# A fused graph network on one core: a new order of work, the setup inside it, and the lower halves of splits on GpSimd

## The chip, the cores and the metric

The kernel runs on one core of one Trainium2 chip. The metric is device time in microseconds for one execution; the kernel before was run three times: 2189.07, 2190.72 and 2198.83, median 2190.72. A core has TensorE (PE), VectorE (DVE), ScalarE (ACT), GpSimd (POOL) and SyncE (SP), which here issues all DMAs. The engines run their own lists of instructions in order and wait for each other by semaphores.

## The reference

For each of 8 independent graphs (1024 nodes, 128 features, a random 0/1 adjacency with some 8 neighbours per node) four layers run one behind the other, each after a layer norm with relu, each added to x:

```python
h = jnp.maximum(_layernorm(x, axis=-1), 0.0)
x = x + _L0_gnn_ref(h, adj, ...)   # attention, 4 heads of 32, masked by adj, softmax, output projection, layer norm
h = jnp.maximum(_layernorm(x, axis=-1), 0.0)
x = x + _L1_gnn_ref(h, adj, ...)   # 3 rounds: m = h @ weight[i]; aggr = A^T m; GRU cell
h = jnp.maximum(_layernorm(x, axis=-1), 0.0)
x = x + _L2_gnn_ref(adj, h, ...)   # maximum over the first 25 neighbours, then relu([x, agg] @ W + b)
h = jnp.maximum(_layernorm(x, axis=-1), 0.0)
x = x + _L3_gnn_ref(h, ..., adj, adj)   # 2 graph convolutions by mean over in-neighbours, elu
```

## The kernel before

One graph passes through five groups of stages, and two graphs are under way at once: while graph g is in attention and the GRU (`attend`, `close`, `recur`), graph g-1 is in the neighbour maximum and the convolutions (`choose`, `convolve`).

**Attention.** 32 steps per graph, one for each tile of 128 rows and each head. In a step TensorE makes the scores (`scores`), VectorE masks them and finds the row maximum (`masked`, L1237; called mask 0 to 31 here), ScalarE takes the exponential (L795), TensorE transposes (L973), ScalarE evicts (L802), and after four heads TensorE weighs the values (L987). The mask is 0 or -2^100, written by GpSimd from the raw int32 adjacency in tiles of 128x1024 (`barred_tile`, L735). Each row tile is closed by `recip`, `keep`, `scale`, `output`, `y_add`, `x_mid` and `affine_a`. Two of these need a reciprocal root, which GpSimd computes (`rstd_y` and `rstd_a`, L697 and L700). After the last row tile `max_all` (L712) takes the largest degree over all partitions on GpSimd.

**GRU.** Three layers with 16 + 16 gather matmuls (L929) and the gates (L1031). Products here are made of fp16 halves: a value is split into an upper half (ScalarE) and a lower half (value less upper half, VectorE), and both pass through TensorE. The splits: q and k (`part_low`, L1228), the state (`state_low`, L1302), the aggregate (`u_low`, from PSUM), the natural layout (`alow`: layer 0 from SBUF at L1213, later layers from PSUM at L1218), the features for the neighbour maximum (`blow`, L1213) and for the convolution (`dlow`, likewise).

**Neighbour maximum.** For each of 48 slots a one-hot matrix (`onehot`, L1392) picks one neighbour of each node by two pairs of matmuls (`pick`, L1090 and L1091) into PSUM bank G, and VectorE takes the running maximum (`max`, L1399, 96 per graph). `counts` and `count_all` (L717, a maximum over partitions on GpSimd) find whether more slots are needed; `table` on VectorE reads the answer. GpSimd also writes a second form of the adjacency (`edge1_tile`, L725) for the convolutions.

**The order.** Everything after the constants stands in a plan: `plan_of` adds each stage with its engines, a cost, the stages it needs, a due time and the PSUM banks it takes; `Plan.ordered` then takes again and again the ready stage that could start first (rounded to SLACK), of those the one due first. The result is one fixed list, and each engine emits its stages in that order. Due times come from a table of numbers (PERIOD, BEGIN, STEP, ... in the first lines). Ahead of the plan stands a stage of its own: constants are loaded, identities made, the message weights folded and split; it ends with a barrier of all engines (L583).

Of the kernel before, what the change touches and what calls it, by code (L numbers as in the profile page):

```python
# [48 lines left out]
HOP = 0.15  # L49
# [68 lines left out]
def plan_of():  # L118
# [11 lines left out]
    def normalise(w, g, due, after):  # L130

        for j in halves:
            add("dve", 1.6, (f"stats_{w}", g, j), after[j], due=due)
        add("pool", 2.1, (f"rstd_{w}", g), (f"stats_{w}", g, 1), due=due)
        add("dve", 0.15, (f"shift_{w}", g), (f"rstd_{w}", g), due=due)

    def begin(g):

        due = (g - 1) * PERIOD + BEGIN
        add("sp", 0.6, ("h_load", g), *both("ahigh", g - 1, 0), *both("alow", g - 1, 0), *both("turn_a", g - 1),  # L140
            lag=3.5, due=due)
        for t in range(2):
            add("sp", 0.6, ("raw", g, t), ("barred", g - 1, TILES - 2 + t), lag=3, due=due)
        normalise("c", g, due, [("h_load", g)] * HALVES)
        for j in halves:
            add("act", 2.0, ("affine_c", g, j), ("shift_c", g), due=due)
            add("pe", 0.6, ("turn_h", g, j), ("affine_c", g, j), due=due, turns=[(f"{g}.hxT{j}", "a", ("hx_T", g, j))])
            add("act", 0.6, ("hx_T", g, j), ("turn_h", g, j), due=due)
        for i, w in enumerate("qk"):
            for j in halves:  # L150
                add("pe", 0.9, ("project", g, i, j), ("hx_T", g, j), due=due,
                    turns=[(f"{g}.{w}{j}", "a", ("part_whole", g, i, j))])
                add("act", 0.7, ("part_whole", g, i, j), ("project", g, i, j), ("part_low", g, i - 1, j), due=due)
                add("act", 0.65, ("part_high", g, i, j), ("part_whole", g, i, j), due=due)
                add("dve", 0.7, ("part_low", g, i, j), ("part_high", g, i, j), due=due)
# [6 lines left out]
        add("pool", 2.45, ("beta", g), ("x_load", g), due=due)  # L162

    def attend(g):

        for s in range(STEPS):
            t, hd = s // HEADS, s % HEADS
            due = g * PERIOD + STEP * s
            if hd == 0:
                if t >= 2:  # L170
                    add("sp", 0.6, ("raw", g, t), ("barred", g, t - 2), lag=3, due=due)
# [1359 lines left out]
```

## Time and profile before

| what | value |
|---|---|
| profiled execution | 2202.17 us, span 2200.3 us |
| mean granted clock of TensorE | 0.925 |
| TensorE busy | 1782.9 us, 81% |
| VectorE busy | 1600.3 us, 73% |
| ScalarE busy | 1219.5 us, 55% |
| GpSimd busy | 652.9 us, 30% |
| HBM read, written | 77.08 MB, 4.19 MB |
| TensorE share of the chain that ended last | 46% |
| "issue" share of that chain | 17% |

The profiled execution took 11.5 us more than the median of the three timed ones. A row of the timeline has the start, the time, the engine, the line, the operation and in brackets how long the engine was idle before and what ended that. Busy time of TensorE is modelled at the ends of matmuls; "issue" is time in which an engine waited for nothing that the profile shows.

### The profile page before, as it was taken

How to read it: one execution, taken by the hardware profiler on the slowest of the kernel's cores; microseconds unless marked ns; L12 is line 12 of the kernel's file. 1: busy time of each engine (PE TensorE's matmuls, PEld its weight loads, DVE VectorE, ACT ScalarE, POOL GpSimd, SP SyncE). 2: the span in 40 equal slices, each digit the busy share in tenths (PEclk: the TensorE clock that was granted, in tenths of full speed). 3: DMA queues.
4: the chain of work that ended last, by engine and by line, in shares of the span. 5: the costliest groups of instructions: out<-in, count | busy, mean ns of one | idle time of the engine just before them, and what ended most of it. 6: DMA issues, size and time to landing. Idle time of an engine off the chain costs nothing.

```text
span 2200.3 us, 38139 instructions
## 1 busy us (share of the span) xinstructions
PE 1782.9 (81%) x13433; PEld 986.0 (45%) x13433; DVE 1600.3 (73%) x3395; ACT 1219.5 (55%) x2177; POOL 652.9 (30%) x496
## 2 busy tenths in 40 slices
PE   2777788896987969898798787889798987988766
PEld 1453455353543535444463444535364444634213
DVE  2554588775987669785798567887698768886883
ACT  2785677365854558446683466736585566725201
POOL 5710241017410273003720047102741047100410
PEclk7898899898998989999899899999899999999998
DMA  4500210023100231012300123002310112000200
GB/s 146 142 2 10 68 59 1 10 49 106 59 11 1 59 107 47 11 29 68 96 21 10 39 68 97 11 10 54 110 50 11 39 58 71 8 1 1 67 10 10
DMA packets 55554, 100.61 MB, mean 46 GB/s; under 512 B 4800, under 2 KB 30656, under 8 KB 55360
## 3 DMA queue, kind: packets, MB, share of 16 engines
q1 hardware_dynamic: 55360, 98.07, 15.8%
q8 instruction: 117, 1.92, 0.4%
q14 instruction: 77, 0.63, 0.1%
HBM read 77.08 MB, written 4.19 MB: 37 GB/s over the span
## 4 chain that ended last, share of the span: by engine, by line
PE 46%; DVE 18%; issue 17%; POOL 11%; ACT 3%; DMA 3%; DVEq 2%; POOLq 0%; ACTq 0%; SPq 0%
PE AB L1031 7%; PE AB L929 7%; PE G L929 5%; DVE uT L1399 5%; PE G L1090 5%; POOL edge L725 4%; POOL edge L735 4%; PE G L1091 4%; PE O L987 3%; PE AB L973 3%; DMA raw<-in_adj_dram 3%; DVE masked L1237 2%; PE AB L963 2%; DVE onehot L1392 2%; PE G L1160 1%
## 5 line engine op out<-in xcount | busy, mean ns | idle before, releaser
L1399 DVE TENSOR_TENSOR uT<-uT,G 128x512 f32<-128x512 f32 x768 | 509.2, 679 | 58.3 <-PE G L1091 57.7
L1090 PE MATMUL G<-onehot,high 128*128 128x512 f16 x776 | 310.0, 400 | 169.0 <-DVE uT L1399 131.1
L795 ACT ACTIVATE masked<-masked,negmax 128x1024 f32<-128x1024 f32 x256 | 293.7, 1147 | 123.8 <-DVE negmax L1237 122.1
L802 ACT ACTIVATE probT<-AB 128x512 f32<-128x512 f32 x512 | 297.5, 591 | 90.5 <-PE AB L973 89.7
L973 PE MATMUL AB<-ident,masked 128*128 128x128 f32 x2048 | 319.7, 283 | 28.4 <-ACT probT L802 16.8
L1091 PE MATMUL G<-onehot,low 128*128 128x512 f16 x776 | 310.7, 400 | 0.0
L973 PEld LDWEIGHTS AB<-ident,masked 128*128 128x128 f32 x2048 | 240.8, 144 | 133.2 <-ACT masked L795 60.9
L725 POOL TENSOR_SCALAR edge<-raw 128x1024 uint8<-128x1024 int32 x64 | 235.3, 3677 | 87.7 <-DMA raw<-in_adj_dram 77.3
L1237 DVE CUSTOM_DVE_ANT_0 masked<-AB,edge 128x1024 f32<-128x1024 f32 x192 | 234.2, 1220 | 20.8 <-PE AB L973 11.4
L1090 PEld LDWEIGHTS G<-onehot,high 128*128 128x128 f16 x776 | 77.3, 100 | 331.0 <-issue 204.8
L735 POOL TENSOR_SCALAR edge<-raw 128x1024 bf16<-128x1024 int32 x48 | 177.4, 3697 | 119.5 <-PE G L1064 64.5
L963 PE MATMUL AB<-stack 128*128 128x512 f16 x512 | 163.2, 402 | 52.2 <-DVE negmax L1237 32.8
L842 ACT ACTIVATE probT<-AB,half_b 128x512 f32<-128x512 f32 x120 | 82.1, 684 | 158.2 <-PE AB L1031 158.1
L1392 DVE TENSOR_SCALAR onehot<-edgeT,slotnum 128x2048 f16<-128x2048 f16 x192 | 153.9, 803 | 12.5 <-PE G L1091 11.8
L929 PE MATMUL AB<-edge,ahigh 128*128 128x512 f16 x384 | 150.8, 393 | 0.4 <-DVE alow L1213 0.4
L929 PE MATMUL AB<-edge,alow 128*128 128x512 f16 x384 | 149.4, 389 | 0.0
L987 PE MATMUL O<-probT,v 128*32 128x128 f32 x4096 | 142.8, 282 | 2.7 <-ACT probT L802 2.6
L686 POOL TENSOR_SCALAR rstd_d<-meanvar_d 128x8 f32<-128x8 f32 x8 | 2.0, 248 | 454.5 <-DVE meanvar_d L1196 454.5
L1031 PE MATMUL AB<-ahT,whh 128*128 128x512 f16 x432 | 123.3, 396 | 9.4 <-DVE ahT L1302 8.4
L987 PEld LDWEIGHTS O<-probT,v 128*32 128x32 f32 x4096 | 108.2, 112 | 41.4 <-issue 40.8
L1031 PE MATMUL AB<-attU,wgate 128*128 128x512 f16 x432 | 117.8, 383 | 2.6 <-issue 2.6
L768 ACT ACTIVATE edgeT<-G 128x512 f16<-128x512 f32 x128 | 75.1, 592 | 68.2 <-PE G L1085 67.8
(182 smaller groups left out, 2950.7 us busy)
## 6 DMA issues: line engine op xcount, KB each, us to landing
raw<-in_adj_dram SPq DMA_DIRECT2D x128, 512.0 KB, 3.7
stack<-probT SPq DMA_DIRECT2D x128, 128.0 KB, 2.5
ah<-in_x_dram SPq DMA_DIRECT2D x8, 512.0 KB, 4.2
ax<-in_x_dram SPq DMA_DIRECT2D x8, 512.0 KB, 4.2
out_dram<-hc SPq DMA_DIRECT2D x8, 512.0 KB, 3.2
rows<-in_rows_dram SPq DMA_DIRECT2D x1, 320.0 KB, 3.8
probT<-in_wihT_dram SPq DMA_DIRECT2D x1, 192.0 KB, 2.5
probT<-in_whhT_dram SPq DMA_DIRECT2D x1, 192.0 KB, 2.9
```

The source lines that it names most:

```text
L725: nc.gpsimd.tensor_scalar(edge1[:, t, :], raw1[:, :], 1.0, float(F8_ONE), op0=ALU.is_equal, op1=ALU.mult).then_inc(edge1_ready, 1)
L735: nc.gpsimd.tensor_scalar(barred_of(t), raw[:, t % 2, :], 0.0, -BIG, op0=ALU.is_equal, op1=ALU.mult).then_inc(barred_ready, 1)
L795: nc.scalar.activation(masked[:, s % WINDOWS, :], masked[:, s % WINDOWS, :], ACT.Exp, scale=-1.0, bias=negmax[:, s:s + 1], accum_out=rowsu ...
L802: nc.scalar.activation(probT[:, s % RING, half_tiles(j), :], in_tiles(PT[:, j, :]), ACT.Copy).then_inc(probT_ready[j], 1)
L929: last = nc.tensor.matmul(bank, part[:, t, :], mask[:, t, half(j)], start=(t == 0 and i == 0), stop=(t == TILES - 1 and i == 1))
L973: last = nc.tensor.transpose(PT[:, j, t * P:(t + 1) * P], masked[:, s % WINDOWS, m * P:(m + 1) * P], ident[:, :])
L987: last = nc.tensor.matmul(O[HEAD * hd:HEAD * (hd + 1), 0:P], v[:, m, HEAD * hd:HEAD * (hd + 1)], probT[:, (t * HEADS + hd) % RING, m, :], ...
L1031: last = nc.tensor.matmul(bank, w, src, start=(k == 0), stop=(k == len(passes) - 1))
L1090: nc.tensor.matmul(bank, high[:, t, :], hot[:, half(j)], start=True, stop=False)
L1091: return nc.tensor.matmul(bank, low[:, t, :], hot[:, half(j)], start=False, stop=True)
L1237: nc.vector.tensor_tensor_reduce(out=masked[:, s % WINDOWS, :], in0=S[:, :], in1=barred_of(s // HEADS), scale=-1.0, scalar=3.0e38, op0=ALU ...
L1399: nc.vector.tensor_tensor(uT[:, half(j)], uT[:, half(j)], wait_filled(dve, turn), op=ALU.max).then_inc(empty(turn), 1)
```

## The change

Three things in one step:

1. The lower halves whose value doesn't lie in PSUM are made by GpSimd, not VectorE: `part_low` (4 per graph), `state_low` (6), `blow` (2), `alow` of layer 0 (2, now `alow_first`) and `dlow` of convolution 0 (2, now `dlow_first`): 16 per graph, 128 in all.
2. The stage of constants is part of the plan (`prepare`), with waits where its results are first used; the barrier is gone.
3. The plan's costs, due times and numbers are others, and so is the order.

```diff
-PERIOD, BEGIN, STEP, RECUR, LAYER = 255, 198.2, 2.55, 151, 25
-CHOOSE, SLOT, CONVOLVE, SLACK = 238, 3.75, -36, 0.05
-EDGE, EDGE1, RANK, TURN_EDGE = 60, 93.5, 62, 4.7
+PERIOD, BEGIN, STEP, RECUR, LAYER = 258.15, 220, 3.01, 158, 29.03
+CHOOSE, SLOT, CONVOLVE, SLACK = 249.95, 3.55, 17.4, 0.02
+EDGE, EDGE1, RANK, TURN_EDGE = 54.9, 11.2, 18.02, 34.98
+LATE, RAW, TABLE = 3, 4, 100
 RINGS = {"a": 4, "b": 3}
...
+    def prepare():
+
+        add("sp", 2.0, ("weights", 0), ("h_load", 0), lag=4)
+        add("pool", 2.0, ("idents", 0))
+        add("dve", 0.6, ("biases", 0), ("weights", 0))
+        for l in range(LAYERS):
+            add("pe", 0.9, ("fold", 0, l), ("weights", 0), due=20, turns=[(f"fold{l}", "b", ("split", 0, l))])
+            add("dve", 1.6, ("split", 0, l), ("fold", 0, l), due=20)
+        add("dve", 1.6, ("split_h", 0), ("weights", 0), due=20)
+        add("pe", 0.2, ("turn_bias", 0), ("weights", 0), ("idents", 0), due=20,
+            turns=[("bvT", "b", ("bias_T", 0))])
+        add("dve", 0.3, ("bias_T", 0), ("turn_bias", 0), due=20)
+        add("pe", 0.3, ("fold_bias", 0), ("bias_T", 0), due=20, turns=[("bo", "b", ("bias_out", 0))])
+        add("dve", 0.3, ("bias_out", 0), ("fold_bias", 0), due=20)
...
-                add("dve", 0.7, ("part_low", g, i, j), ("part_high", g, i, j), due=due)
+                add("pool", 1.3, ("part_low", g, i, j), ("part_high", g, i, j), due=due)
...
-            add("dve", 0.7, ("alow", g, 0, j), ("ahigh", g, 0, j), due=due)
+            add("pool", 1.3, ("alow_first", g, j), ("ahigh", g, 0, j), due=due)
...
-            add("dve", 0.7, ("state_low", g, 0, j), ("state_high", g, 0, j), due=due)
+            add("pool", 1.3, ("state_low", g, 0, j), ("state_high", g, 0, j), due=due)
...
-                    add("dve", 0.7, ("state_low", g, l + 1, j), ("state_high", g, l + 1, j), due=due)
+                    add("pool", 1.3, ("state_low", g, l + 1, j), ("state_high", g, l + 1, j), due=due)
...
-            add("dve", 0.7, ("blow", g, j), ("bhigh", g, j), due=due)
+            add("pool", 1.3, ("blow", g, j), ("bhigh", g, j), due=due)
...
-        add("dve", 0.8, ("table", g), ("count_all", g), due=due)
-        add("dve", 0.6, ("first", g), *both("pool", g - 1), due=due)
+        add("dve", 0.8, ("table", g), ("count_all", g), due=due + TABLE)
+        add("dve", 0.6, ("first", g), *both("pool", g - 1), ("fold_bias", 0), due=due)
...
-            add("dve", 0.7, ("dlow", g, 0, j), ("dhigh", g, 0, j), due=due)
+            add("pool", 1.3, ("dlow_first", g, j), ("dhigh", g, 0, j), due=due)
...
-        nc.all_engine_barrier(sems_to_clear=range(sems[0].num, sems[-1].num + 1))
...
+                def weights(g):
+                    for dst, src in LOADS:
+                        sp.dma_start(dst[tuple([slice(None)] * len(dst.shape))], src).then_inc(const_loaded, 16)
...
+                def low_part(dst, src, highs, j, done):
+                    nc.gpsimd.tensor_tensor(dst[:, half_tiles(j), :], src[:, half_tiles(j), :], highs[:, half_tiles(j), :],
+                                            op=ALU.subtract).then_inc(done, 1)
+
+                def part_low_(g, i, j):
+                    pool.wait_ge(part_high, HALVES * (2 * g + i) + j + 1)
+                    nc.gpsimd.tensor_tensor(parts[i][1][:, half(j)], qk32[:, half(j)], parts[i][0][:, half(j)],
+                                            op=ALU.subtract).then_inc(part_low, 1)
+
+                def state_low_(g, l, j):
+                    n = count(g, LAYERS, l) * HALVES + j + 1
+                    pool.wait_ge(state_high, n)
+                    nc.gpsimd.tensor_tensor(ahT2[:, 1, half(j)], ahT[:, half(j)], ahT2[:, 0, half(j)],
+                                            op=ALU.subtract).then_inc(state_low, 1)
+
+                def blow(g, j):
+                    pool.wait_ge(high_ready, HALVES * g + j + 1)
+                    low_part(low, h, high, j, low_ready)
+
+                def alow_first(g, j):
+                    pool.wait_ge(ahigh_ready, count(g, LAYERS, 0) * HALVES + j + 1)
+                    low_part(alow, ah, ahigh, j, alow_ready)
+
+                def dlow_first(g, j):
+                    pool.wait_ge(dhigh_ready, count(g, CONVS, 0) * HALVES + j + 1)
+                    low_part(clow, hc, chigh, j, dlow_ready)
+
...
+                def split(g, l):
+                    turn = f"fold{l}"
+                    in_parts(wait_filled(dve, turn)[:, 0:GATES * DIM], wgate[:, 0, l, :],
+                             wgate[:, 1, l, :]).then_inc(empty(turn), 1)
+
+                def split_h(g):
+                    dve.wait_ge(const_loaded, 16 * len(LOADS))
+                    in_parts(whh[:, :], whh2[:, 0, :], whh2[:, 1, :]).then_inc(biases_ready, 2)
```

Where the order moves instructions, at the places that the prediction speaks of.
```order
L686 TENSOR_SCALAR rstd_b<-meanvar_b 128x8
L689 TENSOR_TENSOR rstd_b<-rstd_b,minus_half 128x8
L706 TENSOR_TENSOR ax<-ax,rows 128x1024
L735 TENSOR_SCALAR edge<-raw 128x1024 x3
L725 TENSOR_SCALAR edge1<-raw1 128x1024
L717 ISA
L717 ISA slots_all<-slots_f 128x8
L735 ISA
L735 TENSOR_SCALAR edge<-raw 128x1024
L725 TENSOR_SCALAR edge1<-raw1 128x1024
L735 TENSOR_SCALAR edge<-raw 128x1024 x2
L725 TENSOR_SCALAR edge1<-raw1 128x1024
```

(one more tile, `barred_first`, and then `rstd_y` follow). The same stretch of GpSimd's list in the changed kernel:

```order
L679 TENSOR_TENSOR ax<-ax,rows 128x1024
L708 TENSOR_SCALAR edge<-raw 128x1024 x2
L712 TENSOR_TENSOR low<-h,high 128x512
L690 ISA
L690 ISA slots_all<-slots_f 128x8
L712 ISA
L712 TENSOR_TENSOR low<-h,high 128x512
L698 TENSOR_SCALAR edge1<-raw1 128x1024
L708 TENSOR_SCALAR edge<-raw 128x1024 x2
L698 TENSOR_SCALAR edge1<-raw1 128x1024
L708 TENSOR_SCALAR edge<-raw 128x1024 x2
L698 TENSOR_SCALAR edge1<-raw1 128x1024
```

`count_all` stands behind two tiles rather than four, between the two new halves, and nine tiles in all rather than ten stand ahead of `rstd_y`.

GpSimd at the end of attention of graph 3, where `maxdeg_all` is the maximum of `max_all`. Before:

```order
L697 TENSOR_SCALAR rstd_a<-meanvar_a 128x1
L700 TENSOR_TENSOR rstd_a<-rstd_a,minus_half 128x1
L712 ISA
L712 ISA maxdeg_all<-maxdeg 128x1
L697 ISA
L697 TENSOR_SCALAR rstd_y<-meanvar_y 128x1
```

and now, with `ahT2` the halves of the state and `alow` those of the natural layout:

```order
L685 ISA
L685 ISA maxdeg_all<-maxdeg 128x1
L723 ISA
L723 TENSOR_TENSOR ahT2<-ahT,ahT2 128x512
L668 TENSOR_SCALAR rstd_y<-meanvar_y 128x1
L671 TENSOR_TENSOR rstd_y<-rstd_y,minus_half 128x1
L668 TENSOR_SCALAR rstd_a<-meanvar_a 128x1
L671 TENSOR_TENSOR rstd_a<-rstd_a,minus_half 128x1
L712 TENSOR_TENSOR alow<-ah,ahigh 128x512
L723 TENSOR_TENSOR ahT2<-ahT,ahT2 128x512
```

The first half of the state stands behind `max_all` and ahead of `rstd_y` of the last row tile; before, it was in VectorE's list.

TensorE at that place, behind the first half of the gather: `gate_hn` (`ahT,whh`), which waits for that half of the state, and what stands behind it in its list. Now:

```order
L1030 MATMUL O<-wo,attU 128x128
L1118 MATMUL G<-onehot,high 128x512
L1119 MATMUL G<-onehot,low 128x512
L1113 MATMUL G<-edgeT,before 128x512
L1118 MATMUL G<-onehot,high 128x512
L1119 MATMUL G<-onehot,low 128x512
L1059 MATMUL AB<-ahT,whh 128x512 x3
L1118 MATMUL G<-onehot,high 128x512
L1119 MATMUL G<-onehot,low 128x512
L1113 MATMUL G<-edgeT,before 128x512
```

One pick and one `rank` (L1113) more than before stand ahead of `gate_hn`; behind it stand seven to nine picks and `degree`.

## Rows read from the trace of the kernel before

**Rows 1.** The page, busy time of each engine.

```profile
PE 1782.9 (81%) x13433; PEld 986.0 (45%) x13433; DVE 1600.3 (73%) x3395; ACT 1219.5 (55%) x2177; POOL 652.9 (30%) x496
```

**Rows 2.** Stages: length, busy (count) of PE, PEld, DVE, ACT, POOL; clock; DMA.

```profile
756.31:817.30 60.99, 42.72 (x347) 24.59 (x345) 37.95 (x68) 36.60 (x66) 44.71 (x17) 0.93 0.32 96
817.30:895.96 78.66, 71.77 (x770) 45.25 (x770) 69.19 (x161) 63.47 (x116) 28.88 (x30) 0.94 0.15 42
895.96:1012.06 116.10, 104.15 (x561) 51.95 (x561) 90.58 (x196) 52.22 (x93) 7.49 (x13) 0.96 0.12 28
```

**Rows 3.** Timeline of GpSimd, 756 to 815 us: start, us, instruction, idle before.

```profile
756.31 0.24 POOL L686 TENSOR_SCALAR rstd_b<-meanvar_b 128x8 f32<-128x8 f32 x1 [21.62 <-DVE meanvar_b L1196]
...
761.56 11.13 POOL L735 TENSOR_SCALAR edge<-raw 128x1024 bf16<-128x1024 int32 x3 [0.94 <-PE G L1064]
...
783.43 0.39 POOL L717 PARTITION_ALL_REDUCE slots_all<-slots_f  x1 [7.04 <-issue]
791.11 3.68 POOL L735 TENSOR_SCALAR edge<-raw 128x1024 bf16<-128x1024 int32 x1 [7.29 <-issue]
...
814.03 0.24 POOL L697 TENSOR_SCALAR rstd_y<-meanvar_y 128x1 f32<-128x1 f32 x1
```

**Rows 4.** Timeline of VectorE, 765 to 827 us.

```profile
765.56 1.32 DVE L1213 TENSOR_TENSOR low<-h,high 128x512 f16<-128x512 f32 x1 [1.49 <-ACT high L760]
...
783.85 0.16 DVE L1371 TENSOR_SCALAR slots_all<-slots_all 1x8 f32<-1x8 f32 x1 [5.11 <-POOL slots_all L717]
...
815.05 1.17 DVE L1277 SCALAR_TENSOR_TENSOR ax<-ah,rstd_y,ax 128x128 f32<-128x128 f32 x1 [7.25 <-issue]
...
817.26 1.22 DVE L1237 CUSTOM_DVE_ANT_0 masked<-AB,edge 128x1024 f32<-128x1024 f32 x1
...
826.22 1.22 DVE L1237 CUSTOM_DVE_ANT_0 masked<-AB,edge 128x1024 f32<-128x1024 f32 x1 [0.26 <-PE AB L963]
```

**Rows 5.** Timeline of TensorE at 817 us.

```profile
817.49 0.58 PE L1090 MATMUL G<-onehot,high 128*128 128x512 f16 x1 [9.61 <-DVE uT L1399]
```

**Rows 6.** Timeline of VectorE, GpSimd and TensorE, 905 to 923 us.

```profile
905.71 0.69 DVE L1302 TENSOR_TENSOR ahT<-ahT 128x512 f16<-128x512 f32 x1 [1.26 <-ACT ahT L833]
...
915.50 0.35 DVE L1277 SCALAR_TENSOR_TENSOR ax<-ah,rstd_y,ax 128x128 f32<-128x128 f32 x1 [1.52 <-issue]
...
906.07 0.57 POOL L712 PARTITION_ALL_REDUCE maxdeg_all<-maxdeg  x1 [6.04 <-issue]
914.48 0.25 POOL L697 TENSOR_SCALAR rstd_y<-meanvar_y 128x1 f32<-128x1 f32 x1 [7.84 <-issue]
...
910.41 0.81 PE L1031 MATMUL AB<-ahT,whh 128*128 128x512 f16 x3
...
922.62 0.63 PE L929 MATMUL AB<-edge,ahigh 128*128 128x512 f16 x1
```

**Rows 7.** Timeline of the start, GpSimd, VectorE, SyncE's queue and TensorE.

```profile
24.25 3.65 POOL L735 TENSOR_SCALAR barred_first<-raw 128x1024 bf16<-128x1024 int32 x1 [20.45 <-DMA raw<-in_adj_dram]
...
47.25 2.65 SPq L661 DMA_DIRECT2D stack<-probT  x4
...
51.76 1.04 PE L963 MATMUL AB<-stack 128*128 128x512 f16 x2 [7.61 <-DMA stack<-probT]
```

**Rows 8.** Groups by line: count, busy us and mean ns, idle before.

```profile
L1399 DVE TENSOR_TENSOR uT<-uT,G 128x512 f32<-128x512 f32 x768 | 509.2, 679 | 58.3 <-PE G L1091 57.7
...
L1302 DVE TENSOR_TENSOR ahT<-ahT 128x512 f16<-128x512 f32 x48 | 32.9, 686 | 22.7 <-ACT ahT L833 10.7 <-issue 7.6 <-DVEq L1428 4.4
...
L700 POOL TENSOR_TENSOR rstd_a<-rstd_a,minus_half 128x1 f32<-128x1 f32 x64 | 38.2, 597 | 5.3
...
L706 POOL TENSOR_TENSOR ax<-ax,rows 128x1024 f32<-128x1024 f32 x8 | 18.8, 2351 | 0.1
```

More of the change, by code:

```diff
@@ L161, in begin @@
         add("sp", 0.6, ("x_load", g), *both("x_add", g - 1), lag=5, due=due)
-        add("pool", 2.45, ("beta", g), ("x_load", g), due=due)
+        add("pool", 2.45, ("beta", g), ("x_load", g), ("weights", 0), due=due)
     def attend(g):
@@ L218, in recur @@
             for k in range(2):
[L219 removed]
+                add("pe", 3.6, ("gather", g, l, k), ("alow", g, l, k) if l else ("alow_first", g, k), *([("masked", g, STEPS - 1), *both("prob_T", g, STEPS - 1), *each("edge", g)] if l == 0 else []),
                     turns=() if k else turns, due=due)
@@ L736, in barred_tile @@
                                             op1=ALU.mult).then_inc(barred_ready, 1)
-                does = {"barred": barred_tile, "rstd_b": rstd_of("b"), "rstd_c": rstd_of("c"), "rstd_d": rstd_of("d"), "rstd_y": rstd_tile("y"),
+                def low_part(dst, src, highs, j, done):
[19 more added lines that the diff above has]
+                    low_part(clow, hc, chigh, j, dlow_ready)
+                does = {"part_low": part_low_, "state_low": state_low_, "blow": blow, "alow_first": alow_first,
+                        "dlow_first": dlow_first, "idents": idents, "barred": barred_tile, "rstd_b": rstd_of("b"), "rstd_c": rstd_of("c"),
+                        "rstd_d": rstd_of("d"), "rstd_y": rstd_tile("y"),
                         "rstd_a": rstd_tile("a"), "beta": beta, "max_all": max_all, "count_all": count_all,
@@ L799, in prob_T @@
                     act.wait_ge(turned[j], count(g, STEPS, s) + 1)
+                    if g == 0 and s == 0:
+                        for layer in range(LAYERS):
+                            wait_drained(act, f"fold{layer}")
+                        act.wait_ge(biases_ready, 4)
                     if s >= RING:
@@ L932, in gather_half, with fold, turn_bias, fold_bias @@
                             last.then_inc(full(turn), 1)
+                def fold(g, l):
+                    turn = f"fold{l}"
+                    pe.wait_ge(const_loaded, 16 * len(LOADS))
+                    nc.tensor.matmul(fill(turn)[:, 0:GATES * DIM], wmsgT[:, l, :], wih[:, :], start=True,
+                                     stop=True).then_inc(full(turn), 1)
+                def turn_bias(g):
+                    pe.wait_ge(const_loaded, 16 * len(LOADS))
+                    pe.wait_ge(ident_set, 9 + SLOTS + 1)
+                    nc.tensor.transpose(fill("bvT")[:, 0:P], rows[:, BV, :], ident[:, :]).then_inc(full("bvT"), 1)
+                def fold_bias(g):
+                    wait_drained(pe, "bvT")
+                    nc.tensor.matmul(fill("bo")[:, 0:P], uT[:, 0:P], wo[:, :], start=True,
+                                     stop=True).then_inc(full("bo"), 1)
                 def turn_h(g, j):
+                    if g == 0:
+                        pe.wait_ge(ident_set, 9 + SLOTS + 1)
                     pe.wait_ge(hx_ready, TILES * g + PER_HALF * (j + 1))
```

218 lines of the change are left out of this document (93 added, 125 removed).

## The prediction

> **What bounds the kernel now.** I read the share of each engine first: TensorE is busy 1782.9 us of 2200.3, VectorE 1600.3, GpSimd 652.9 [rows 1]. None is full, so the waits decide. The stages of one graph in the steady state came next, graph 3 [rows 2]. I cut it at three points: at 756.31 GpSimd starts rstd_b for graph 2 (call it R), at 817.30 mask 8 of graph 3 begins, at 895.96 its last mask, and at 1012.06 the next R comes. The pieces are 60.99, 78.66 and 116.10 us, 255.75 together. In the first, TensorE works 42.72 and VectorE 37.95 us: a third is lost. In the second VectorE works 69.19 of 78.66 and is the bound. In the third TensorE works 104.15 of 116.10 and nearly is.
>
> The loss in the first piece is GpSimd's queue. After R it does rstd_b, beta, four tiles, then the maximum over partitions in count_all. Five more tiles and the first tile of the next mask follow, and only then rstd_y, at 814.03, 57.7 us after R [rows 3]. VectorE waits 5.11 us for count_all in find_table and 7.25 us for rstd_y in x_mid [rows 4], and TensorE stands 9.61 us behind that [rows 5]. The second place is max_all at the end of attention, with 6.04 and 7.84 us [rows 6]. The third is the start: the first mask's scores come at 51.76 [rows 7].
>
> **The change, part by part.**
>
> *Moved halves.* 16 subtractions per graph, 128 in all, go from VectorE to GpSimd. On VectorE one takes 0.69 us alone [rows 8], and frees 0.60 from start to start. GpSimd's price isn't in this trace. The nearest row is its two-input addition over 128x1024, 2.35 us [rows 8]: half as many elements give 1.18 if the time goes with the elements, 2.35 if it doesn't at all, and below 0.6 (what its power over one column takes, in the same kind of instruction [rows 8]) I see nothing. I take 1.25, beside the half, and keep 0.6 and 2.35 for the range. So VectorE loses 128 x 0.60 = 77 us of work and GpSimd gets 128 x 1.25 = 160, to 813 us, or 37% of the span: it isn't full. Of the 16, 12 lie in the third piece, where TensorE bounds. There I count little: 12 x 0.60 = 7.2 us less VectorE work, less the contention below, and a fifth to a third of the rest, 1.5 us.
>
> *Contention.* One of the VectorE subtractions beside a GpSimd tile took 1.32 us [rows 4], against 0.69 alone: 0.63 more. In the third piece GpSimd's new 12 x 1.25 = 15 us are an eighth of 116; about 37 VectorE instructions there read SBUF twice, so some 4.6 are met, 2.9 us, which I took off above. The Trainium skill (SBUF — State Buffer, "SBUF: two separate sides") says that the port pair which GpSimd and such VectorE instructions share is locked for a whole instruction. By that rule one that meets a tile of 3.6 us would wait up to 3.6. The row speaks against the full rule, 0.63; for the short moved halves rule and row give nearly the same, 4.6 x 0.6 = 2.8 us, so the sum stays.
>
> *The new order after R.* Each graph now has, between R and rstd_y, 9 tiles (six masks, three edge1) in place of 10, and two moved blow halves: 57.7 - 3.7 + 2 x 1.25 = 56.5. count_all stands two tiles earlier but between the two blow halves, so the first pick waits for two changes of kind: R + 2.0 + 2.4 + 0.9 + 7.4 + 1.25 + 7.0 + 0.4 + 7.3 + 1.25 = R + 30. In VectorE's order 14 maxima and masks up to 9 (graph 3) or 8 (graph 4) stand ahead of x_mid: VectorE's work from R + 30 to there is about 21 us (7 masks of 1.24, 13 maxima that take 0.68 [rows 8] and follow each other at 0.60, three onehots of 0.9, small ones), so it is ready at R + 51 to 53 and still waits, 4 to 5 us in place of 7.25. But then it goes on with mask 10 (or 9), at R + 61 to 63. Before, mask 8 started at R + 61 and mask 10 at 826.22, R + 69.9 [rows 4]. So mask 10 is some 8 us earlier. From it to the last mask three to four more maxima are done (51 ahead of the last mask, 48 before): + 2.5. Net 5.5 us earlier, for the six graphs 2 to 7: -33. Graph 1 has no convolution beside it and less to gain: -3.
>
> *The new order at max_all.* Before, VectorE made state_low at 905.71, and gate_hn ran on TensorE at 910.41, while GpSimd changed kinds [rows 6]. Now state_low stands behind max_all and the change back, ahead of rstd_y. GpSimd is free at about 916 (914.48, plus 1.6 since x_mid 6 stands later on VectorE), so gate_hn starts at 917.5, and TensorE, at that place at 911, stands 6.3 us. rstd_y comes 1.25 + 1.6 later, x_mid 7 at 920 in place of 915.50, alow at 927, and the second half of the gather at 927.3 in place of 922.62 [rows 6]. Against these 4.7 us stands work that TensorE now has done by then: degree, a transpose, ranks and three to four picks, 4.3 us. Net + 0.5. TensorE's work of the third piece as a whole grows by 1.3 us (what leaves attention: degree 1.7, ranks; less picks); the moved halves of layers 2 and 3 and of dlow lengthen chains on which TensorE waits by 0.56 each, + 1. With the -1.5 above: +1.3 per graph, eight graphs, +10.
>
> *The start.* Constants, identities and the folded weights are no longer a stage of their own, which ended with a barrier; the first raw tile lands 17.8 us earlier (GpSimd's first tile was at 24.25 [rows 7]). But GpSimd then has beta, five tiles for masks, one for edge1 and four moved halves ahead of the last part_low: 6.5 + 3.7 + 1.9 + (wait for constants to 13) + 2.35 + 6 x 3.7 + 4 x 1.25 = 42.5, where the queries' loads were issued from 47.25 [rows 7]. I take -5. 12 would be it if the tiles weren't ahead; 0 if DMAs that now share 3 MB slow them.
>
> *The end.* In the last graph count_all comes 1.5 us later, and two dlow halves cost 0.56: +2.
>
> **Sum.** -33 - 3 + 10 - 5 + 2 = -29 us. The profiled execution took 2202.17 with a span of 2200.3; the median of the runs is 2190.72, 11.5 below. I take the sum off the median: 2162.
>
> **Rivals.**
> - *A. VectorE's relief counts in full.* For it: TensorE waits for VectorE all through picks, and VectorE works 90.58 of 116.10 in the third piece. Against it: TensorE's 104.15 there. All 7.2 - 2.9 us in 7 graphs, not 1.5: 7 x 2.8 = 20, and a latency price of nothing, 7: 2135.
> - *B. The POOL queue keeps the pace.* The first picks wait until R + 30 and raw tiles land late behind the store on SP, so mask 10 stays at R + 68: the 36 us of gain shrink to about 3: 2195.
> - *C. The other side: TensorE behind state_low.* While it stands 6.3 us, everything in its queue stands, VectorE's maxima with it, and the clock sinks (granted 0.93 to 0.96 in [rows 2]); the 4.3 us of other work then come on top rather than into the gap. From about 4.5 us a graph on the gains are gone. At 5.5 us for 8 graphs: +44, 2206.
> - *D. GpSimd's halves cost 2.35 us* and each lies on a path of TensorE in 5 places a graph: 5 x 8 x 1.1 = +44: 2206, counted with C.
> - *E. All moved halves lie on the path:* 128 x (1.25 - 0.69) = 72 less the 7 counted: 2227. Against it: in the order most of them have other work of TensorE queued ahead of their user. The Trainium skill (GPSIMD Engine Reference, "Engine selection") gives elementwise work with two inputs to VectorE, since GpSimd takes about twice as long for it; by that the change shouldn't be made. The rows agree on the ratio: 2.35 us for 1024 columns and 0.69 for 512, 1.7 times.
> - *F. The change doesn't do what it says:* the order of operations is seen in the built program, so only the time can differ.
>
> **How the numbers follow.** Forecast 0.48, A 0.13, B 0.16, C and D 0.18, E 0.05. Half a per cent, 11 us, is about what a measurement here tells from none: faster is below 2180, slower above 2202. The forecast gives 0.44 to faster and 0.04 to same, A 0.13 faster, B 0.04, 0.10 and 0.02, C and D 0.01, 0.05 and 0.12, E slower. That is 0.62, 0.19 and 0.19. The likeliest case's own range is 2145 to 2180; the range for 8 in 10 goes from 2130, just past A, to 2206, the middle of C.
>
> **What would show it.** Start: first mask at 48, not 53. After R: count_all's wait before the second blow half, first maximum near R + 31, x_mid's wait of 4 to 5 us, mask 10 at R + 61 to 63. max_all: gate_hn on TensorE waiting 5 to 7 us for GpSimd's state_low. The moved halves at 1.2 to 1.3 us, and VectorE 70 to 80 us less busy. The prediction is wrong if the distance R to last mask isn't 3 us or more below 139.65, or last mask to R grows by more than 4.

## The result: no faster, and the profile after

The changed kernel takes 2201.47 us (median of 20 runs), the kernel before 2195.68 in the same runs: ratio 1.0029, 95% interval 1.0017 to 1.0041. That is slower by 0.3%, less than the half per cent that counts here as a change. The forecast was 2162, 29 us faster; the range, 2130 to 2206, holds the time, and the likeliest case is wrong.

The profiled execution of the changed kernel has a span of 2203.9 us, 3.6 more than before. Busy times of the engines after the change:

```profile
PE 1784.1 (81%) x13433; PEld 988.5 (45%) x13433; DVE 1525.4 (69%) x3267; ACT 1228.8 (56%) x2177; POOL 814.7 (37%) x624
```

Against [rows 1] VectorE lost 74.9 us of work (forecast 77) and GpSimd got 161.8 (forecast 160), to 814.7 (forecast 813). Work went where it should, and the time didn't move. So the question is where the relief went.

I cut the span of both traces at the same places as before: the last mask of each graph, the start of the second half of layer 0's gather, and R, where `rstd_b` starts. Sums over the graphs, in us, each worked out from the start times in the timelines:

| stretch | before | changed | difference | forecast |
|---|---|---|---|---|
| start to last mask of graph 0 | 151.0 | 152.3 | +1.3 | -5 |
| R to last mask, graph 1 | 114.0 | 121.4 | +7.4 | -3 |
| R to last mask, graphs 2 to 7 | 818.8 | 780.5 | -38.3 | -33 |
| last mask to second gather half, 8 graphs | 213.4 | 267.1 | +53.7 | +38 (4.7 each) |
| second gather half to R, 8 graphs | 726.9 | 706.8 | -20.1 | -28 (the rest of +10) |
| last R to the end | 176.3 | 175.8 | -0.5 | +2 |
| span | 2200.3 | 2203.9 | +3.6 | -29 |

The gain after R came, and a little more than forecast. Most of it was given back between the last mask and R. The first row tells little: the changed kernel and four runs below with the same list up to there lie between 147.6 and 152.3 us, and the kernel before has 151.0 here and 156.2 in the sixth run, which leaves this stretch as it was. The windows of graph 3 in the changed kernel, cut as in [rows 2], with the last one split once more where TensorE stands, and the three matmuls of `gate_hn` by themselves (columns: stretch, length, busy and count of PE, PEld, DVE, ACT, POOL, then clock, DMA share, GB/s):

```profile
765.16:813.08 47.92, 40.55 (x330) 24.63 (x328) 32.06 (x61) 33.64 (x61) 34.10 (x14) 0.96 0.28 80
813.08:895.18 82.10, 70.73 (x710) 43.12 (x709) 73.68 (x165) 63.46 (x115) 43.20 (x36) 0.98 0.20 64
895.18:1014.24 119.06, 103.40 (x629) 53.28 (x629) 83.02 (x182) 55.47 (x98) 23.86 (x25) 0.97 0.04 10
...
909.79:924.00 14.21, 6.79 (x78) 3.14 (x78) 5.64 (x12) 1.49 (x3) 2.75 (x5) 0.76 0.00 1
916.59:918.05 1.46, 1.46 (x4) 0.58 (x5) 0.00 (x0) 0.00 (x0) 0.79 (x2) 0.50 0.00 0
```

The three pieces are 47.92, 82.10 and 119.06, against 60.99, 78.66 and 116.10. In the stretch 909.79 to 924.00 TensorE is busy for 6.79 of 14.21 us at a granted clock of 0.76. What happens there, in the timelines of GpSimd, TensorE and VectorE (start, us, instruction, idle before):

```profile
907.54 0.38 POOL L685 PARTITION_ALL_REDUCE maxdeg_all<-maxdeg  x1 [5.86 <-issue]
915.39 1.14 POOL L723 TENSOR_TENSOR ahT<-ahT 128x512 f16<-128x512 f32 x1 [7.48 <-issue]
916.53 0.25 POOL L668 TENSOR_SCALAR rstd_y<-meanvar_y 128x1 f32<-128x1 f32 x1
...
927.39 1.16 POOL L712 TENSOR_TENSOR alow<-ah,ahigh 128x512 f16<-128x512 f32 x1 [4.26 <-ACT ahigh L762]
...
909.41 0.38 PE L1119 MATMUL G<-onehot,low 128*128 128x512 f16 x1
916.59 1.46 PE L1059 MATMUL AB<-ahT,whh 128*128 128x512 f16 x3 [6.80 <-POOL ahT L723]
...
929.33 0.38 PE L937 MATMUL AB<-edge,ahigh 128*128 128x512 f16 x1
...
919.01 0.69 DVE L1438 TENSOR_TENSOR uT<-uT,G 128x512 f32<-128x512 f32 x1 [7.59 <-PE G L1119]
...
921.28 0.35 DVE L1327 SCALAR_TENSOR_TENSOR ax<-ah,rstd_y,ax 128x128 f32<-128x128 f32 x1
```

`max_all` changes GpSimd's kind twice, 5.86 us ahead of it and 7.48 behind, as in [rows 6]. Behind it stands the first `state_low`, now GpSimd's, and TensorE stands 6.80 us at `gate_hn` for it. The three matmuls then take 1.46 us where they took 0.81 in [rows 6]: the granted clock over them is 0.50, the lower of its two levels, 1.2 GHz. VectorE stands 7.59 us behind TensorE's pick, and so `x_mid` of the last row tile comes at 921.28 although its `rstd_y` was begun at 916.53. That makes `alow` and the second half of the gather late: 929.33, 34.2 us after the last mask, where before it was 26.6.

The same wait occurs in each graph. The longest waits of TensorE in the changed kernel (total us, times, longest):

```profile
PE AB L1059 <- POOL ahT L723: 62.0, 21, 7.7
PE G L1118 <- DVE uT L1438: 54.6, 75, 3.4
...
PE AB L991 <- DMA stack<-probT: 31.6, 4, 20.0
...
PE G L1118 <- POOL low L712: 13.2, 6, 8.7
```

62.0 us for `state_low`, in 21 waits; those at the first `gate_hn` of each graph hold 51.9 of it (3.07, 7.70, 7.31, 6.80, 6.33, 7.66, 6.81, 6.23). Picks had waited 131.1 us for VectorE's maximum and now wait 54.6. Most of that fall isn't VectorE's relief: with the new order and all halves on VectorE (the first experiment below) it is already 83.9. The same wait in the kernel before and in that run:

```profile
PE G L1090 <- DVE uT L1399: 131.1, 94, 9.6
```

```profile
PE G L1090 <- DVE uT L1437: 83.9, 80, 5.6
```

### The profile page after: what moved, and what is told of

Same layout as the page of the kernel before. It is cut to its first block, busy times and chain, and to the rows that moved or that the text cites. A ratio compares the mean times of both kernels' runs of the same rounds, so it can differ in the third digit from the quotient of the medians.

```text
span 2203.9 us, 38132 instructions
## 1 busy us (share of the span) xinstructions
PE 1784.1 (81%) x13433; PEld 988.5 (45%) x13433; DVE 1525.4 (69%) x3267; ACT 1228.8 (56%) x2177; POOL 814.7 (37%) x624
## 4 chain that ended last, share of the span: by engine, by line
PE 38%; issue 17%; DVE 17%; POOL 15%; ACT 7%; DVEq 2%; DMA 2%; SPq 0%; POOLq 0%; ACTq 0%
PE AB L1059 6%; POOL edge L708 6%; DVE uT L1438 5%; POOL edge L698 5%; PE G L937 5%; PE AB L937 5%; PE G L1118 4%; PE AB L1001 3%; PE G L1119 3%; PE O L1015 3%; DVE masked L1287 3%; POOL barred_first L708 2%; DVE onehot L1431 2%; ACT masked L799 1%; PE AB L991 1%
## 5 line engine op out<-in xcount | busy, mean ns | idle before, releaser
L1118 PE MATMUL G<-onehot,high 128*128 128x512 f16 x776 | 309.0, 398 | 96.0 <-DVE uT L1438 54.6
L1001 PE MATMUL AB<-ident,masked 128*128 128x128 f32 x2048 | 331.0, 287 | 37.4 <-ACT masked L799 25.1
L1001 PEld LDWEIGHTS AB<-ident,masked 128*128 128x128 f32 x2048 | 246.0, 146 | 162.9 <-ACT masked L799 88.2
L1431 DVE TENSOR_SCALAR onehot<-edgeT,slotnum 128x2048 f16<-128x2048 f16 x192 | 157.3, 819 | 10.6 <-PE G L1119 8.7
L723 POOL TENSOR_TENSOR ahT<-ahT 128x512 f16<-128x512 f32 x48 | 63.8, 1329 | 260.5 <-ACT ahT L841 211.5
L1015 PE MATMUL O<-probT,v 128*32 128x128 f32 x4096 | 143.1, 282 | 8.2 <-ACT probT L810 8.2
L937 PE MATMUL AB<-edge,ahigh 128*128 128x512 f16 x384 | 147.6, 384 | 0.8 <-POOL alow L712 0.8
L1287 DVE CUSTOM_DVE_ANT_0 masked<-AB,barred_first 128x1024 f32<-128x1024 f32 x64 | 78.1, 1220 | 56.4 <-issue 25.7
```

The source lines that it names most:

```text
L937: last = nc.tensor.matmul(bank, part[:, t, :], mask[:, t, half(j)], start=(t == 0 and i == 0), stop=(t == TILES - 1 and i == 1))
L1001: last = nc.tensor.transpose(PT[:, j, t * P:(t + 1) * P], masked[:, s % WINDOWS, m * P:(m + 1) * P], ident[:, :])
L1015: last = nc.tensor.matmul(O[HEAD * hd:HEAD * (hd + 1), 0:P], v[:, m, HEAD * hd:HEAD * (hd + 1)], probT[:, (t * HEADS + hd) % RING, m, :], ...
L1118: nc.tensor.matmul(bank, high[:, t, :], hot[:, half(j)], start=True, stop=False)
L1287: nc.vector.tensor_tensor_reduce(out=masked[:, s % WINDOWS, :], in0=S[:, :], in1=barred_of(s // HEADS), scale=-1.0, scalar=3.0e38, op0=ALU ...
```

## The experiments

Two theories. **S (stall):** TensorE's stand behind `max_all` and `state_low` is on the path in full, with its after-effects. **W (work):** the stand is filled by work that is done elsewhere anyway, and the piece grew because the order puts more picks there. In all the experiments that move stages, the order is the finished list of the kernel named, and only the stages said are taken out and put in elsewhere, or emitted by another engine at the same place of the list; so no planner shifts anything else.

**The order alone.** All halves back on VectorE, in the new list.

```diff
-                does = {"part_low": part_low_, "state_low": state_low_, "blow": blow, "alow_first": alow_first,
-                        "dlow_first": dlow_first, "idents": idents, ...     # GpSimd
+                does = {"idents": idents, ...                               # GpSimd
+                does = {"part_low": part_low_, "state_low": state_low_, ... # VectorE
```

> The changed kernel's order and merged setup, with all 16 lower halves per graph back on VectorE, at the places that they have in the order now. Theory S (the stall): the 6.2 to 7.7 us per graph that TensorE stands at the first gate_hn behind GpSimd count in full; with the halves on VectorE they are gone, VectorE has some 75 us more work, mostly where TensorE bounds: 2150 to 2170 us, gate_hn waits under 1 us. Theory W (the work): the stall is filled by other work, as the prediction had it, and the pieces between the last mask and rstd_b grew because the order put more picks there: this stays, and VectorE's added work costs a little: 2190 to 2210.

Measured: 2150.62 us, ratio 0.9787 (0.9770 to 0.9804). The new order with its merged setup, without the moved halves, is 2.1% faster than before, as S expected; how the two share it isn't shown. Cut as in the table above and set against the kernel before: the start -7.8, graph 1 +0.7, R to last mask of graphs 2 to 7 -47.6, last mask to the second gather half +19.0, from there to R -13.5, the end -5.7. So of the 33.6 us that the changed kernel lost between the last mask and R, 5.5 are the order's and 28.1 the halves', and after R the halves took 9.4 us back of the 47.6 that the order gains.

**Only layer 0's two `state_low` back on VectorE.**

```diff
+                def state_low_first(g, l, j):   # VectorE, layer 0 only, with a semaphore of its own
+                    dve.wait_ge(state_high, count(g, LAYERS, 0) * HALVES + j + 1)
+                    nc.vector.tensor_tensor(ahT2[:, 1, half(j)], ahT[:, half(j)], ahT2[:, 0, half(j)],
+                                            op=ALU.subtract).then_inc(first_low, 1)
```

> The changed kernel with the two state_low of layer 0 alone on VectorE; order as it is. Theory S: gate_hn starts some 6 us earlier in each of 8 graphs and the time falls by 40 to 50 us, to 2150 to 2162. Theory W: under 1 us per graph, 2193 to 2201.

Measured: 2164.47, ratio 0.9851 (0.9833 to 0.9869), just above S and far from W. 16 of the 128 moved subtractions carry 1.8% of the time, some 39 us, where the stands add up to 51.9. W fell with this run.

**`max_all` later**, all halves on GpSimd.

```diff
             ORDER, TURN = plan_of()
+            for g in range(BATCH):
+                ORDER.remove(("max_all", g))
+                ORDER.insert(ORDER.index(("state_low", g, 1, 1)) + 1, ("max_all", g))
```

> The changed kernel with max_all moved in the order behind the second state_low of layer 1, into an idle stretch of GpSimd of 11 us; all halves on GpSimd. The two changes of kind (5.9 and 7.5 us) then lie there. Theory S: first gate_hn no longer waits, the next graph's first part_low comes 3 us later, which costs up to 3 us per graph: 2155 to 2180. Theory W: 2195 to 2205.

Measured: 2143.27, ratio 0.9740 (0.9721 to 0.9759), below what even S expected. Graph 3 in this trace, the stretch from last mask to R, and GpSimd where `max_all` now stands, and TensorE's first `gate_hn`:

```profile
878.03:990.23 112.20, 105.23 (x629) 54.85 (x629) 83.34 (x182) 55.85 (x98) 24.26 (x26) 0.95 0.04 11
...
935.96 0.38 POOL L688 PARTITION_ALL_REDUCE maxdeg_all<-maxdeg  x1 [6.03 <-issue]
943.08 1.15 POOL L720 TENSOR_TENSOR probT<-masked,probT 128x512 f16<-128x512 f32 x1 [6.74 <-issue]
...
892.49 0.81 PE L1062 MATMUL AB<-ahT,whh 128*128 128x512 f16 x3
```

The changes of kind cost the same, 6.03 and 6.74 us, but GpSimd had nothing else to do. `gate_hn` runs 14.5 us after the last mask (before 14.4, changed 21.4), without a wait and in 0.81 us. The piece is 112.20 us long in place of 119.06. TensorE's busy time over the whole kernel falls from 1784.1 to 1767.1 us for the same 13433 matmuls, at a mean granted clock of 0.948 for 0.935: part of the gain is the clock. It isn't in every graph, as in this one the piece has 105.23 us of busy time for 103.40 in the changed kernel, at 0.95 for 0.97.

**The halves alone**, in the kernel before.

```diff
-                        "x_mid": x_mid, ..., "state_low": state_low_, ..., "blow": blow, ...   # VectorE
+                does = {"part_low": part_low_, "state_low": state_low_, "blow": blow, "alow": alow_first,
+                        "dlow": dlow_first, "barred": barred_tile, ...                         # GpSimd
```

> The kernel before, its order and its own setup, with the 16 lower halves per graph on GpSimd. In its order, too, state_low of layer 0 stands behind max_all. Theory S: TensorE stands some 7 us at the first gate_hn in each graph, and the time rises by 35 to 55 us, 2230 to 2250 us, less up to 20 us that VectorE's relief gives. Theory W: the stall is filled, and only the longer chains count: 2195 to 2210.

Measured: 2248.48, ratio 1.0225 (1.0207 to 1.0243). TensorE's stand is here too, shorter:

```profile
934.97 1.46 PE L1063 MATMUL AB<-ahT,whh 128*128 128x512 f16 x3 [4.18 <-POOL ahT L750]
...
PE AB L1063 <- POOL ahT L750: 39.0, 10, 6.3
```

The size is what S expected, but not all of it lies where S puts it. From last mask to R the sum is 961.5 us, 21.2 more than before; from R to the last mask 951.3, 18.5 more. So there is a second cost of the halves, after R. The last mask of graph 0 is 6.8 later, too, but only 1.6 later than in the sixth run, so a cost at the start isn't shown by it.

The next group filled the table of two orders, two engines and two places of `max_all`, so that each effect has its own comparisons.

**`max_all` late, halves on VectorE, new order** (the edits of the first and the third run together):

> The changed kernel's order with max_all behind layer 1's second state_low (as e3), and all lower halves on VectorE. Against e3 this is the move of the halves alone, with the stall out of the way. Theory R (relief): VectorE's 66 us less work are worth something where max_all is out of the way, so this is slower than e3: 2150 to 2160. Theory Q (queue): the halves in GpSimd's list wait behind tiles at the start (7 us), in graph 1 (7 us) and before the first picks, which outweighs the relief: 2125 to 2142.

Measured: 2125.71, ratio 0.9676 (0.9653 to 0.9700): theory Q.

**`max_all` late in the kernel before**, nothing else:

> The kernel before with max_all behind layer 1's second state_low, nothing else. Here state_low is on VectorE, so only rstd_y of the last row tile stands behind max_all, and with it x_mid, alow and the second half of the gather. Theory Y: this second chain costs some 3 us per graph (e2 to e3 gave 22 us between last mask and rstd_b): 2170 to 2185. Theory N: TensorE has other work there, 2190 to 2202.

Measured: 2178.57, ratio 0.9912 (0.9886 to 0.9938): theory Y. Last mask to R is 917.1 us in sum, 23.2 less than before. The place of `max_all` had cost the kernel before some 20 us already, by way of `rstd_y`, `x_mid` and `alow` [rows 6].

**Halves on GpSimd and `max_all` late, old order:**

> The kernel before's order with the halves on GpSimd and max_all late: e4 without its stall. Theory S: e4's loss of 49 us goes and more, as from the changed kernel to e3 (58 us): 2185 to 2200. If the old order has its loss elsewhere (between rstd_b and the last mask e4 lost 18 us): 2205 to 2225.

Measured: 2206.50, ratio 1.0059 (1.0036 to 1.0082). That is above what S expected and at the lower end of the other case. Moving `max_all` took 1.7 percentage points off, the stand's share and what the sixth run gained; against that run, which has the same order and place of `max_all`, the halves still cost 1.47 points: from R to the last mask the sum is 953.5 us for 931.1.

**`count_all` behind both blow halves**, added to the third run:

```diff
+                ORDER.remove(("count_all", g))
+                ORDER.insert(ORDER.index(("blow", g, 1)) + 1, ("count_all", g))
+                ORDER.remove(("table", g))
+                ORDER.insert(ORDER.index(("max", g, 40, 0)), ("table", g))
```

> e3, and count_all moved behind the second blow half, VectorE's table moved to pick 40. Before the first pick GpSimd then changes kind not at all rather than twice. Theory T: first picks start some 10 us earlier and VectorE's wait of 4 us for the table is gone: 3 to 5 us per graph, 2105 to 2125. Theory F: the three tiles and rstd_y behind it bound (rstd_y isn't moved by it): 2138 to 2150.

Measured: 2137.71, ratio 0.9731 (0.9709 to 0.9753), against 0.9740 of the third run: the intervals overlap, nothing that can be told. The edit did what it should to the first picks: after the R of graph 2 the first maximum starts at R + 23.1 for 28.4 in the third run. But `rstd_y` starts at R + 54.5 for 54.1, and VectorE only waits longer for it in `x_mid`, 64.4 us in all for 27.5:

```profile
DVE ax L1334 <- issue: 64.4, 8, 10.7
```

From R to the last mask the sum is 900.5 for 902.3. So the first picks aren't what bounds after R: `rstd_y`, behind the tiles and `count_all`, came no earlier. The end is 5.6 us shorter and the way from the last mask to R 7.6 longer, the latter for a reason that isn't shown.

The ratios to the kernel before, together, the last column in percentage points:

| | halves on VectorE | halves on GpSimd | cost of the halves, points |
|---|---|---|---|
| old order, `max_all` early | 1 | 1.0225 | +2.25 |
| new order, `max_all` early | 0.9787 | 1.0029 (the change) | +2.42 |
| old order, `max_all` late | 0.9912 | 1.0059 | +1.47 |
| new order, `max_all` late | 0.9676 | 0.9740 | +0.64 |

The new order is worth 1.9 to 2.4% in three of the pairs and 3.2% in the fourth; the moved halves cost in every row, and less where the stand is gone.

Then the remaining 0.64 points: which halves cost them.

**State halves alone on GpSimd**, and **the other ten alone**, both on top of the fifth run:

```diff
+                does = {"state_low": state_low_, "idents": idents, ...   # GpSimd; the other ten on VectorE
```

> e5 (the changed order, max_all late) with state_low of all three layers on GpSimd (6 of the 16 halves per graph) and the other ten on VectorE. From e5 to e3 all 16 cost 18 us: the stretch from the last mask to rstd_b gained 6, the start lost 5, graph 1 lost 8, the end lost 5. Theory P (place): state_low lies in none of the losing places and is what relieves VectorE: 5 us under e5, 2115 to 2122. Theory U (uniform price): each half costs about the same wherever it is, 6/16 of 18 us: 2130 to 2135.

> e5 with the complement on GpSimd: part_low, blow, alow of layer 0 and dlow of convolution 0 (10 of 16), state_low on VectorE. Theory P: carries all of the losses at the start, in graph 1 and at the end, 2142 to 2150. Theory U: 10/16 of 18 us, 2135 to 2138.

Measured: 2119.51, ratio 0.9651 (0.9630 to 0.9671), and 2142.25, ratio 0.9748 (0.9726 to 0.9770). Place decides, not number: the six state halves per graph cost nothing that can be seen (the intervals of 0.9651 and 0.9676 overlap), the other ten cost 0.7%. One place where they cost is graph 1. The blow halves stand behind `count_all`, its second change of kind and a tile each. GpSimd and TensorE in the changed kernel, 264 to 282 us:

```profile
264.21 0.39 POOL L690 PARTITION_ALL_REDUCE slots_all<-slots_f  x1 [6.27 <-issue]
271.45 3.68 POOL L708 TENSOR_SCALAR edge<-raw 128x1024 bf16<-128x1024 int32 x1 [6.85 <-issue]
275.21 1.15 POOL L712 TENSOR_TENSOR low<-h,high 128x512 f16<-128x512 f32 x1
276.45 3.63 POOL L708 TENSOR_SCALAR edge<-raw 128x1024 bf16<-128x1024 int32 x1
280.15 1.15 POOL L712 TENSOR_TENSOR low<-h,high 128x512 f16<-128x512 f32 x1
...
281.36 0.61 PE L1118 MATMUL G<-onehot,high 128*128 128x512 f16 x1 [8.68 <-POOL low L712]
```

TensorE stands 8.68 us for the second one (8.77 in the run with these ten halves, no such wait in the fifth). From R to the last mask graph 1 takes 121.4 us with the halves on GpSimd and 114.4 without. This wait is not the only one of that size there: in the eighth run it is gone, and graph 1 still takes 121.0, as VectorE then waits 7.2 us for `rstd_y` in `x_mid`. With the ten halves on GpSimd the first maximum of the last graph comes at R + 28.8, against R + 22.8 in the fifth run, and from the last R to the end are 175.7 us against 170.9. At the start the four halves of q and k stand between tiles: the last mask of graph 0 is at 147.6 to 152.3 in the five runs of the new order that have them on GpSimd and at 143.1 to 147.6 in the five that don't, 4.5 us apart in the mean.

**The wait in `x_mid`.** In the fifth run VectorE still waits for `rstd_y` there, 32.0 us in all.

```diff
+            for g in range(2, BATCH):
+                at = ORDER.index(("rstd_y", g, 0))
+                ORDER.remove(("rstd_y", g, 0))
+                tiles = [i for i in range(at) if ORDER[i][0] in ("barred", "edge1")]
+                ORDER.insert(tiles[-2], ("rstd_y", g, 0))
```

> e5 with the first rstd_y of graphs 2 to 7 two tiles earlier in GpSimd's list. VectorE waits about 5 us for it in x_mid, five or six times. If that wait is on the path: 2100 to 2112. If TensorE or the tiles bound there: 2120 to 2130.

Measured: 2124.00, ratio 0.9680 (0.9659 to 0.9701), nothing. Waits of VectorE in the fifth run, and then in this one:

```profile
DVE ax L1329 <- issue: 32.0, 8, 5.6
```

```profile
DVE shift_a L1341 <- POOL rstd_a L679: 36.3, 8, 7.0
...
797.66 0.16 DVE L1341 SCALAR_TENSOR_TENSOR shift_a<-meanvar_a,rstd_a 128x1 f32<-128x1 f32 x1 [4.07 <-POOL rstd_a L679]
```

The wait went and came back one step later in the same chain: `shift_a` waits 36.3 us for `rstd_a`, which stands behind the tiles that `rstd_y` had passed. No run moved both steps.

**Both together:**

> e9 and e11 together: state_low on GpSimd, max_all late, the first rstd_y two tiles earlier. If both edits are worth what theory P and the wait of 5 us say: 2090 to 2108; if neither, 2120 to 2135.

Measured: 2121.94, ratio 0.9676 (0.9650 to 0.9701), no better than the state halves alone. The lowest median is that of the new order with `max_all` late and the state halves on GpSimd, 3.5% faster than before and 3.8% than the change as made; the fifth, eleventh and twelfth run can't be told from it. Its engines' busy times:

```profile
PE 1760.3 (83%) x13433; PEld 985.9 (47%) x13433; DVE 1566.2 (74%) x3347; ACT 1226.9 (58%) x2177; POOL 723.2 (34%) x544
```

## Why the prediction was wrong, point by point

- **Prices of the moved work: right.** The five groups of halves in the changed kernel add to 157.3 us, 1.23 each for 1.25; the one-group means go from 1.16 (`clow`) to 1.33 (the state's). VectorE's relief 74.9 for 77. Thirteen halves, not twelve, lie in the third piece (in graph 3 all but `blow` and one `alow`).
- **After R: right in mechanism and about right in size.** In graph 3 `count_all` stands between the blow halves with 5.97 and 7.04 us, the first maximum starts at R + 28.2 (forecast 31), `rstd_y` at R + 54.0 (56.5), the wait in `x_mid` is 3.2 us (4 to 5), mask 10 at R + 59.0 (61 to 63), and the piece shrank by 9.7 us. Over graphs 2 to 7 it gave 38.3 us, for 33. That this is nearly the forecast is in part two errors that cancel, as the first run shows: the order gave 47.6, and the halves took 9.4 back, for which the sum had set only their time in GpSimd's queue. These are the lines:

```profile
784.13 0.39 POOL L690 PARTITION_ALL_REDUCE slots_all<-slots_f  x1 [5.97 <-issue]
791.56 1.14 POOL L712 TENSOR_TENSOR low<-h,high 128x512 f16<-128x512 f32 x1 [7.04 <-issue]
...
819.12 0.24 POOL L668 TENSOR_SCALAR rstd_y<-meanvar_y 128x1 f32<-128x1 f32 x1
...
793.40 0.69 DVE L1438 TENSOR_TENSOR uT<-uT,G 128x512 f32<-128x512 f32 x1 [2.28 <-PE G L1119]
...
820.14 1.17 DVE L1327 SCALAR_TENSOR_TENSOR ax<-ah,rstd_y,ax 128x128 f32<-128x128 f32 x1 [3.22 <-issue]
...
824.14 1.22 DVE L1287 CUSTOM_DVE_ANT_0 masked<-AB,edge 128x1024 f32<-128x1024 f32 x1
```

- **The stand at `gate_hn`: foreseen.** Forecast 6.3 us; measured 6.80 in graph 3, 6.2 to 7.7 in graphs 1 to 7, and 3.1 in graph 0. Its release, forecast at 917.5 with the last mask where it was before, came at 916.59 with the last mask 0.8 us earlier.
- **The step that failed** is the one after: "Against these 4.7 us stands work that TensorE now has done by then, ... 4.3 us. Net + 0.5." It has two faults.

  The first is size: the second gather half came 6.7 us later (mean of 8 graphs), not 4.7. By the first run 2.4 of this is the order's own, without any stand; the rest is more than the forecast's chain because VectorE, too, stood behind TensorE: the maxima ahead of `x_mid` in its list wait for picks that wait for `gate_hn`. The sum had let `x_mid` go when `rstd_y` was ready; it went when VectorE's queue came to it, 2.1 us later than forecast. And the clock had fallen.

  The second is the comparison. The work done ahead belongs to the order, with or without the stand: the rest up to R takes 706.8 us in the changed kernel, 704.6 with only the first state halves taken back, and 708.4 with `max_all` late, while the stretch ahead of it falls from 267.1 to 231.6 and 205.4. Nor is it a net gain there: with the order alone the stretch ahead is 19.0 us longer than before and the rest 13.5 shorter. The work didn't fill the stand; it was set against it only in the sum. The rest fell by 2.5 us per graph, where the forecast's terms make 3.5 (4.3 and 1.5 less, 1.3 and 1 more): in graph 3, on which the sum was made, it did fall by 4.5, but in graph 5 it rose by 0.3 and in graph 1 by 2.2.

  Together this is 33.6 us for the forecast's 10; 16 of the 24 missed are the late gather, 8 the rest. Per graph it is 4.2 us, just above the 4 that the forecast named as a sign that it is wrong; in graph 3 alone it is 3.0.
- **Rival C named it**: the stand holds everything, VectorE's maxima and the clock with it, 5.5 us per graph. Taking it away alone (second run) brought 37.7 us between last mask and R, 4.7 us per graph. It had a chance of 0.18 together with D, and should have had the most: all that spoke for the likeliest case against it was the sum of the step above. That its time, 2206, is near the measured 2201.5 is in part luck: this place missed the forecast by 24 us, not by 44, and most of the rest is the start and graph 1.
- **The start and graph 1: the second fault**, 6 and 10 us, of which the 6 lie within the scatter of that stretch. The last `part_low` was forecast at 42.5 and started at 42.75, but the first mask came at 50.5 rather than 48, and the masks behind it went at 5.5 us each while the queries' loads landed. That graph 1's blow halves stand behind `count_all` and two tiles was in the order, and I had given it nothing.
- **Contention: smaller than the 2.9 us per graph.** The mean maximum takes 680 ns for 679 before, the mean one-hot 819 for 803, 3 us in the whole kernel, by these lines of the page, but the maximum reads PSUM and one input of SBUF, so it isn't of the kind that was counted:

```profile
L1438 DVE TENSOR_TENSOR uT<-uT,G 128x512 f32<-128x512 f32 x768 | 509.0, 680 | 133.4 <-PE G L1119 132.7
...
L1431 DVE TENSOR_SCALAR onehot<-edgeT,slotnum 128x2048 f16<-128x2048 f16 x192 | 157.3, 819 | 10.6 <-PE G L1119 8.7
```

  Single VectorE instructions with both inputs in SBUF that meet a half do take longer. Here one of the state's update takes 1.53 us for 0.69 otherwise, beside a half that takes 1.36 itself:

```profile
1001.92 1.36 POOL L717 TENSOR_TENSOR probT<-masked,probT 128x512 f16<-128x512 f32 x1 [2.71 <-ACT probT L790]
...
1002.30 1.53 DVE L1371 SCALAR_TENSOR_TENSOR ahT<-probT 128x512 f32<-128x512 f32 x1
```

  The locked port pair of the Trainium skill (SBUF — State Buffer, "SBUF: two separate sides") would show as VectorE instructions longer by up to a whole half of 1.2 us; the trace agrees for single ones, 0.84 us longer here. But few met: what all VectorE instructions took above the usual time of their kind is by my estimate 38 us in the changed kernel and 29 before, 1.1 us per graph. On GpSimd's side 28 of the 128 halves took longer than 1.2 us, 9 us more together; the state's mean is 1.33 us. All 28 began while a VectorE instruction with both inputs in SBUF, or a one-hot, was under way, and were longer by what was left of it less some 0.14 us.
- **Rivals A, B, D and E** have no support: VectorE's relief didn't count in full, mask 10 didn't stay, a half cost 1.23 us and not 2.35, and the state's halves cost nothing that can be seen once `max_all` stood elsewhere.

## What to carry to other kernels

An engine that is 30% busy isn't free: look at what stands at the head of its queue when the moved work is due. An instruction that changes the engine's kind twice (here 13 us for 0.4 us of work) belongs where nobody is waiting on that engine, and this is worth looking for before any work is moved: it gave 0.9 points to the kernel before and 2.9 to the changed one. Where TensorE stands, take most of the stand (here 39 us of time for 51.9 us of stands); other work sets it off only if it could not have been done without it. And a wait that is removed in a chain is worth nothing if the next link stands behind the same queue.

## What was new of the hardware

- A change of kind on GpSimd took 5.4 to 6.7 us ahead of the maximum over partitions in the changed kernel and 6.6 to 7.6 us back. In the kernel before it was 5.6 to 6.1 us ahead where a small or a two-input instruction ran just before, 6.9 to 7.1 behind a tile of the adjacency, and 6.9 to 7.8 back; one more, 12.1 us, had VectorE to wait for. The Trainium skill (GPSIMD Engine Reference, "2.1 Instruction dispatch") gives about 6 us for the first call after new code is loaded; the trace agrees for the way there, and the way back is a second such cost, above it, and both recur at each of the 16 maxima.
- GpSimd's subtraction over 128x512, fp32 and fp16 to fp16, took 1.14 to 1.16 us with no VectorE instruction beside it and up to 1.61 where one with both inputs in SBUF, or a one-hot, was under way when it began. VectorE maxima, which read PSUM and SBUF, kept their time (63 beside a half, none above 0.69 us).
- After a stand of 6.8 us TensorE ran at 1.2 GHz: three matmuls in 1.46 us rather than 0.81, with a granted clock of 0.50 over them and 0.76 over those 14 us. With the stands gone from all graphs (third run) the same matmuls had 17 us less of busy time.
